# Constants and features first, table activation on zeros, edge terms in the first graph's banks, relation weights' low halves on VectorE, and new orders on five engines

**Trace summary.** One profiled execution on the slowest core, in us unless ns is written; L12 is line 12 of the kernel. 1 busy time (PEld: TensorE's weight loads), 2 busy tenths in 40 slices (PEclk: granted clock), 3 DMA queues, 4 the chain that ended last, 5 costly groups with the idle time before them and its releaser, 6 DMA issues.

```text
span 131.8 us, 2219 instructions; the slowest of 8 cores (128.1 to 131.8 us)
## 1 busy us (share of the span) xinstructions
PE 109.8 (83%) x729; PEld 67.3 (51%) x729; DVE 95.5 (72%) x284; ACT 81.7 (62%) x179; POOL 70.8 (54%) x119
## 2 busy tenths in 40 slices
PE   0976999899869999999959679699999999999120
PEld 0916744665337544644635147578984548553000
DVE  4005957999999998898699928853392729986992
ACT  0059679980577987688485495577778655353802
POOL 6048974999167039833733418898769634400000
PEclk9999999999999999999999999999999999999955
DMA  2898999930000000000000000000000000000022
GB/s 53 195 290 262 339 321 362 304 152 2 0 2 0 0 5 0 0 0 0 0 5 2 0 0 0 0 5 0 0 5 0 0 0 0 2 5 0 4 78 80
DMA packets 4716, 8.15 MB, mean 62 GB/s; under 512 B 320, under 2 KB 2624, under 8 KB 4576
## 3 DMA queue, kind: packets, MB, share of 16 engines
q1 hardware_dynamic: 4704, 8.00, 19.8%
HBM read 7.48 MB, written 0.52 MB: 61 GB/s over the span
## 4 chain that ended last, share of the span: by engine, by line
PE 63%; DVE 14%; ACT 7%; DMA 5%; issue 4%; POOL 3%; SPq 1%; DVEq 0%; POOLq 0%; ACTq 0%
PE psum L1374 19%; PE psum L1369 6%; PE psum L1370 6%; PE psum L1364 5%; DMA const_sb<-in_consts_dram 5%; PE psum L1365 4%; PE psum L1413 3%; PE psum L1434 3%; DVE stats L1023 3%; PE psum L1360 2%; PE psum L1359 2%; PE psum L1358 2%; PE psum L1387 2%; ACT pair_hi L614 1%; PE psum L1764 1%
## 5 line engine op out<-in xcount | busy, mean ns | idle before, releaser
L383 POOL TENSOR_TENSOR w_lo<-w_raw,w_hi 128x544 f16<-128x544 f32 (+4 forms) x9 | 12.1, 1349 | 11.3 <-ACT w_raw L614 11.3
L383 POOL TENSOR_TENSOR a_lo<-a_in,a_hi 128x512 f16<-128x512 f32 x8 | 10.2, 1271 | 7.2 <-ACT a_hi L614 7.2
L1370 PE MATMUL psum<-h_hi,w_lo 128*128 128x256 f16 (+1 forms) x52 | 11.7, 272 | 0.0
L1369 PE MATMUL psum<-h_hi,w_hi 128*128 128x256 f16 (+1 forms) x52 | 11.7, 273 | 0.0
L614 ACT ACTIVATE pair_hi<-psum 128x256 f16<-128x256 f32 (+1 forms) x15 | 6.8, 477 | 7.0 <-PE psum L1374 5.8
L1364 PE MATMUL psum<-at_hi,pair_hi 128*128 128x512 f16 x24 | 9.1, 380 | 0.7 <-ACT pair_hi L742 0.5
L1374 PE MATMUL psum<-at_hi,pair_lo 128*128 128x512 f16 x32 | 9.2, 379 | 0.0
L1212 DVE SCALAR_TENSOR_TENSOR a_in<-psum,at_in 128x512 f32<-128x512 f32 x8 | 5.4, 687 | 5.2 <-ACT psum L830 5.0
L1365 PE MATMUL psum<-at_lo,pair_hi 128*128 128x512 f16 x24 | 9.1, 379 | 0.0
L1091 DVE TENSOR_REDUCE row<-psum 128x128 f32<-128x896 f32 x8 | 8.7, 1084 | 0.2
L728 ACT ACTIVATE pair_hi<-row,shift,rstd 128x128 f16<-128x128 f32 x16 | 6.6, 482 | 3.0 <-DVE shift L1066 3.0
(11 more groups left out here) (249 smaller groups left out, 370.3 us busy)
## 6 DMA issues: line engine op xcount, KB each, us to landing
w_raw<-in_weights_dram SPq DMA_DIRECT2D x1, 2050.0 KB, 15.2
at_in<-in_adjT_dram SPq DMA_DIRECT2D x4, 512.0 KB, 10.2
a_in<-in_adj_dram SPq DMA_DIRECT2D x2, 512.0 KB, 11.6
bias_sb<-in_biases_dram SPq DMA_DIRECT2D x1, 578.0 KB, 11.7
row<-in_x_dram SPq DMA_DIRECT2D x2, 256.0 KB, 11.0
out_dram<-row SPq DMA_DIRECT2D x4, 128.0 KB, 1.9
w_raw<-in_weights_dram SPq DMA_DIRECT2D x1, 448.0 KB, 10.9
row<-in_xT_dram SPq DMA_DIRECT2D x1, 256.0 KB, 12.6
```

The lines of the kernel that those rows point to most:

```text
L383: return nc.gpsimd.tensor_tensor(dst, src, hi, ALU.subtract)
L1369: nc.tensor.matmul(dst, weights[0], hi, start=start, stop=False)
L1370: nc.tensor.matmul(dst, weights[1], hi, start=False, stop=False)
```

**Starting point.**

| | before |
|---|---|
| median of 3 runs | 134.19 us (133.79 to 134.37) |
| the profiled execution | 133.57 us |
| its span on the slowest core (core 3) | 131.8 us |
| spans of the 8 cores | 128.1 to 131.8 us |
| TensorE busy | 109.8 us (83%) |
| VectorE busy | 95.5 us (72%) |
| ScalarE busy | 81.7 us (62%) |
| GpSimd busy | 70.8 us (54%) |

**Reference program.**

```python
# layer 0: 7 relations: A, A, shift, their transposes, identity; W is (7, 128 + 16, 128)
HW = einsum('bnf,rfo->rbno', x, W[:, :F]) + einsum('rd,rdo->ro', W_edges, W[:, F:])[:, None, None, :]
out = max over r of (A_r @ HW_r) + b
x = layernorm(x + out)
# layer 1: batch norm, two graph convolutions with leaky relu and a skip convolution
# layer 2: (1 + eps) * x + adj @ x, then 128 -> 256 relu -> 128
# layer 3: convolutions of 1 and 17 taps, messages through exp(-distance), then a GRU cell
```

**Change tried.** The queue of loads has the constants and the features of graph 0 ahead of the adjacency, and the two remaining adjacency loads of graph 1 ahead of the biases. The edge terms go to banks 0 and 1 of graph 0. So the transposes of the adjacency no longer wait for `rel_rows_done`; the first products into those banks do. ScalarE no longer writes the scaled copy of the relations' weights; VectorE makes their low halves in one instruction with the scale in it, in place of GpSimd. A Tanh on one column of zeros is added to ScalarE's list, as its fourth stage. The lists of all five engines are new, to the end of the kernel.

```diff
             run([
-                (edges_load, 0), (edges_load, 1), (at_load, 0, 0), (consts_load,), (at_load, 0, 1), (x_load, 0),
-                (w_rel_load,), (w_gcn_load,), (biases_load,), (a_load, 1, 0), (at_load, 1, 0), (x_load, 1),
-                (at_load, 1, 1), (xT_load, 1), (a_load, 1, 1), (w_back_load,), (result_store, 0, 0),
+                (edges_load, 0), (edges_load, 1), (consts_load,), (x_load, 0), (at_load, 0, 0), (at_load, 0, 1),
+                (w_rel_load,), (a_load, 1, 0), (w_gcn_load,), (a_load, 1, 1), (x_load, 1), (at_load, 1, 0),
+                (at_load, 1, 1), (biases_load,), (xT_load, 1), (w_back_load,), (result_store, 0, 0),
...
-            def w_rel_lo():
-                pool.wait_ge(s["w_rel_scaled"], 1)
-                lo_part(w_lo[:, 0:NRELW], w_raw[:, 0:NRELW], w_hi[:, 0:NRELW]).then_inc(s["w_rel_lo_done"], 1)
...
+            def tables():
+                act.wait_ge(s["zeros_done"], 1)
+                nc.scalar.activation(first_use[:], zeros[:, 0:1], ACT.Tanh)
...
-            def w_rel_scaled():
-
-                act.wait_ge(s["w_rel_hi_done"], 1)
-                hi_from(w_raw[:, 0:NRELW], w_raw[:, 0:NRELW], SW).then_inc(s["w_rel_scaled"], 1)
...
-                first, second = graph[1].bank[2], graph[1].bank[3]
+                first, second = graph[0].bank[0], graph[0].bank[1]
...
-                (relation_rows,), (at_hi, 0, 0), (at_hi, 0, 1), (x_hi, 0), (a_hi, 0, 0), (xT_hi, 0), (w_rel_hi,),
-                (a_hi, 0, 1), (ax_hi, 0), (w_rel_scaled,), (sum_rows, 0), (a_hi, 1, 0), (bias_rows,), (atx_hi, 0),
...
+                (relation_rows,), (xT_hi, 0), (x_hi, 0), (tables,), (at_hi, 0, 0), (at_hi, 0, 1), (a_hi, 0, 0),
+                (w_rel_hi,), (a_hi, 0, 1), (a_hi, 1, 0), (sum_rows, 0), (ax_hi, 0), (a_hi, 1, 1), (atx_hi, 0),
...
+            def w_rel_lo():
+                dve.wait_ge(s["w_rel_hi_done"], 1)
+                lo_from(w_lo[:, 0:NRELW], w_raw[:, 0:NRELW], w_hi[:, 0:NRELW], SW).then_inc(s["w_rel_lo_done"], 1)
...
-                (pads,), (zero_products,), (relation_rows_hi,), (at_lo, 0, 0), (relation_ranks,), (x_lo_first,),
-                (at_lo, 0, 1), (a_lo, 0, 0), (xT_lo_first,), (sum_cols, 0), (ax_lo, 0), (a_lo, 0, 1), (sum_tiles, 0),
...
+                (zero_products,), (relation_rows_hi,), (xT_lo_first,), (x_lo_first,), (relation_ranks,),
+                (at_lo, 0, 0), (pads,), (at_lo, 0, 1), (a_lo, 0, 0), (w_rel_lo,), (sum_cols, 0), (a_lo, 0, 1),
+                (sum_tiles, 0), (ax_lo, 0), (a_lo, 1, 0), (atx_lo, 0), (a_lo, 1, 1), (relation_max, 0, 0),
...
-                    nc.tensor.matmul(graph[1].bank[2 + r // 4][:, (r % 4) * C:(r % 4 + 1) * C], edge_f_sb[:, r],
+                    nc.tensor.matmul(graph[0].bank[r // 4][:, (r % 4) * C:(r % 4 + 1) * C], edge_f_sb[:, r],
...
             def transpose_at(half):
...
-                pe.wait_ge(s["rel_rows_done"], 1)
...
             def adjacency_x(g, half):
...
+                elif half == 0:
+                    pe.wait_ge(s["rel_rows_done"], 1)
...
-                (edge_terms,), (warm_up, 1), (warm_up, 4), (transpose_at, 0), (transpose_at, 1), (warm_up, 2),
-                (transpose_x,), (adjacency_x, 0, 0), (adjacency_x, 0, 1), (warm_up, 3), (adjacency_x_lo, 0, 0),
...
+                (warm_up, 1), (warm_up, 4), (edge_terms,), (warm_up, 2), (transpose_x,), (warm_up, 2), (warm_up, 3),
+                (warm_up, 1), (transpose_at, 0), (transpose_at, 1), (warm_up, 2), (adjacency_x, 0, 0),
...
```

More of the change, by code:

```diff
@@ L165, in adj_resnorm @@
         zeros = sb("zeros", [P, N], F16)
+        first_use = sb("first_use", [P, 1])
         psum = ctx.enter_context(nc.psum_tensor("psum", [P, 4 * GRAPHS, N], F32))
@@ L261, in adj_resnorm @@
             zeros_done memsets_done ones_done idents_done vectors_done edge_psum rel_rows_done rank_rel_done w_rel_hi_done
-            w_rel_scaled w_rel_lo_done shift_psum bias_rows_done shift_rows_done shift_rows_hi_done rank_rows_done
+            w_rel_lo_done shift_psum bias_rows_done shift_rows_done shift_rows_hi_done rank_rows_done
             gcn_folded w_gcn_hi_done w_gcn_lo_done rank_gcn_done diag_done rank_out_done
@@ L598, in _ @@
             run([
[L599 to L605, removed]
+                (constants,), (vectors,), (idents,), (x_scaled_last,), (gin_diagonal,), (x_lo_last,), (x_and_bias, 0),
+                (xT_lo_last,), (gcn_fold,), (w_gcn_lo,), (x_and_bias, 1), (weights_lo, 0), (last_biases,),
+                (weights_lo, 1), (weights_lo, 2), (weights_lo, 3), (weights_lo, 4), (hidden_lo_first, 0),
+                (weights_lo, 5), (sums_of_taps, 0), (weights_lo, 6), (hidden_lo_first, 1), (features, 0), (h1_lo, 0),
+                (sums_of_taps, 1), (h1_sum, 0), (tap_sums_lo, 0), (tap_sums_lo, 1), (x3T_and_shift, 0),
+                (h1_sum_lo, 0), (features, 1), (h1_sum, 1), (kernel_lo, 0, 0), (h1_lo, 1), (h1_sum_lo, 1),
+                (kernel_lo, 0, 1), (kernel_lo, 0, 2), (kernel_lo, 0, 3), (kernel_lo, 1, 0), (x3T_and_shift, 1),
                 (kernel_lo, 1, 1), (kernel_lo, 1, 2), (kernel_lo, 1, 3)])
@@ L897, in _ @@
[L897 to L911, removed]
@@ L912, in _ @@
-                (gru_reset, 1, 0), (gru_reset, 1, 1), (gru_update, 1), (gru_cand, 1, 0), (gru_cand, 1, 1),
-                (result_first, 0), (result_rest, 0), (result_first, 1), (result_rest, 1)])
+                (relation_rows,), (xT_hi, 0), (x_hi, 0), (tables,), (at_hi, 0, 0), (at_hi, 0, 1), (a_hi, 0, 0),
+                (w_rel_hi,), (a_hi, 0, 1), (a_hi, 1, 0), (sum_rows, 0), (ax_hi, 0), (a_hi, 1, 1), (atx_hi, 0),
+                (x_hi, 1), (at_hi, 1, 0), (at_hi, 1, 1), (bias_rows,), (xT_hi, 1), (atx_hi, 1), (xT_scaled_last,),
@@ new lines, in _ @@
+                (sum_rows, 1), (ax_hi, 1), (w_gcn_hi,), (shift_rows_hi,), (w_back_hi, 0), (x1_hi, 0), (w_back_hi, 1),
+                (w_back_scaled, 0), (rank_gcn_tiles,), (w_back_hi, 2), (p1_hi, 0, 0), (p1_hi, 0, 1), (w_back_hi, 3),
+                (w_back_hi, 4), (g1_hi, 0, 0), (g1, 0, 0), (g1_hi, 0, 1), (g1, 0, 1), (p2_hi, 0, 0), (p2_hi, 0, 1),
+                (x1_hi, 1), (w_back_hi, 5), (relu2, 0, 0), (relu2, 0, 1), (p1_hi, 1, 0), (p1_hi, 1, 1),
+                (w_back_scaled, 1), (g1_hi, 1, 0), (g1, 1, 0), (g1_hi, 1, 1), (g1, 1, 1), (w_back_scaled, 2),
@@ new lines, in _ @@
+                (x2_hi, 0), (p2_hi, 1, 0), (w_back_scaled, 3), (p2_hi, 1, 1), (w_back_hi, 6), (agg_hi, 0),
+                (relu2, 1, 0), (relu2, 1, 1), (w_back_scaled, 4), (hidden, 0, 0), (hidden_hi, 0, 0), (hidden, 0, 1),
+                (hidden_hi, 0, 1), (x2_hi, 1), (w_back_scaled, 5), (w_back_scaled, 6), (agg_hi, 1), (x3_first, 0),
+                (hidden, 1, 0), (x3T_hi, 0), (hidden, 1, 1), (hidden_hi, 1, 0), (hidden_hi, 1, 1), (features, 0),
+                (h1_hi, 0), (h1, 0), (x3_first, 1), (tap_sums_hi, 0), (x3T_copy, 0), (tap_sums_hi, 1), (left_rows, 0),
@@ new lines, in _ @@
+                (x3T_hi, 1), (h1_sum_hi, 0), (distance_exp, 0, 0), (distance_exp, 0, 1), (features, 1), (h1_hi, 1),
+                (h1, 1), (distance_exp, 0, 2), (kernel_hi, 0, 0), (distance_exp, 0, 3), (left_rows, 1), (x3T_copy, 1),
+                (h1_sum_hi, 1), (kernel_hi, 0, 1), (kernel_hi, 0, 2), (kernel_hi, 0, 3), (distance_exp, 1, 0),
+                (msg, 0), (msg_hi, 0), (distance_exp, 1, 1), (kernel_hi, 1, 0), (gru_hidden, 0), (xc_hi, 0),
+                (distance_exp, 1, 2), (kernel_hi, 1, 1), (distance_exp, 1, 3), (kernel_hi, 1, 2), (nmp_hi, 0),
@@ L917, in _ @@
+                (kernel_hi, 1, 3), (xc_hi, 1), (msg_hi, 1), (gru_reset, 0, 0), (gru_reset, 0, 1), (msg, 1),
+                (gru_cand, 0, 0), (gru_cand, 0, 1), (gru_update, 0), (gru_hidden, 1), (nmp_hi, 1), (gru_reset, 1, 0),
+                (gru_reset, 1, 1), (gru_update, 1), (gru_cand, 1, 0), (gru_cand, 1, 1), (result_first, 0),
+                (result_rest, 0), (result_first, 1), (result_rest, 1)])
         @block.vector
@@ L1311, in _ @@
             run([
-                (pads,), (zero_products,), (relation_rows_hi,), (at_lo, 0, 0), (relation_ranks,), (x_lo_first,),
-                (at_lo, 0, 1), (a_lo, 0, 0), (xT_lo_first,), (sum_cols, 0), (ax_lo, 0), (a_lo, 0, 1), (sum_tiles, 0),
-                (a_lo, 1, 0), (atx_lo, 0), (shift_rows,), (at_lo, 1, 0), (relation_max, 0, 0), (relation_max, 0, 1),
-                (at_lo, 1, 1), (relation_max, 0, 2), (a_lo, 1, 1), (sum_cols, 1), (relation_max, 0, 3),
-                (relation_sum_first, 0), (relation_sum_last, 0), (norm_variance, 0, 0), (sum_tiles, 1),
@@ L1317, in _ @@
[L1317 to L1331, removed]
@@ L1332, in _ @@
-                (norm_root, 0, 2, 6), (agg_lo, 1), (x3_last, 0), (x3T_lo, 0), (hidden_lo_last, 1), (y3, 1),
-                (y3_stats, 1), (norm_variance, 1, 2), (norm_root, 1, 2, 0), (norm_root, 1, 2, 1),
-                (norm_root, 1, 2, 2), (norm_root, 1, 2, 3), (norm_root, 1, 2, 4), (norm_root, 1, 2, 5),
```

(99 more changed lines are left out.)

3 lines of the change are left out of this document (removed).

**Forecast.** It took the chain from the late constants through table load, relation rows and transposes to bound the first 24 us; 134.2 less 2.3 for the front and 0.3 for later lists gave 131.6 us, range 129.6 to 133.9 us.

**Outcome.** Faster: a run takes 1.6% less time than it did.

| | before | after |
|---|---|---|
| median | 133.99 us (133.66 to 134.37, 4 runs) | 131.74 us (131.25 to 132.29, 4 runs) |
| the profiled execution | 133.57 us | 131.25 us |
| spans of the 8 cores | 128.1 to 131.8 us | 128.1 to 129.5 us |

The three runs of the kernel before that were shown ahead of the prediction are among the four here. The ratio is 0.9842 with a 95% interval of 0.9808 to 0.9876, so the change makes the kernel 2.25 us faster. The table's last line already says where to look: the fastest core stands still at 128.1 us, and only the slowest ones come down.

A forecast was written before the change was run, and what follows sets the result against it.

The forecast's parts named there:

- the chain from the constants bounds the front: First 24 us: constants issued at 2.08 us land 6.06 us later, then table load, relation rows and the waiting transposes.
- an earlier front keeps its full worth to the end: Behind the front: work that starts earlier is worth its full shift, if the later lists are no worse.
- The first relation product at 22.2 us, 2.3 us sooner: End of the front: the first relation product, at 24.51 us before, starts near 22.2 us, 2.3 us off the chain.
- The last low half of graph 0's adjacency on VectorE: VectorE in the front: this step, ending at 22.42 us before, ends near 20.0 us.
- The table load about 1.5 us sooner: Start of the kernel: relation rows wait for edge products ending near 6.7 us, so the table load starts 1.5 us sooner.
- The reading of one core as the kernel: Whole kernel: one chain and one 2.3 us shift of its first relation product were counted for the kernel's time.
- What the wait costs: Front: an earlier start was counted as worth its full shift, 2.3 us off the chain.
- The Tanh on zeros counted as nothing: ScalarE, front: the Tanh stands behind the relation rows and gains nothing; the table load stays at the first activation.
- VectorE's added low half as hidden: VectorE, front: one more low half, near 1.15 us, in a stretch where it idles about 3 us.
- 0.3 us for the lists behind the front: Behind the front: new lists gain 0.3 us, since they move small pieces between engines that are already full.

**Why the prediction was right.**

The forecast was 131.6 us in a range of 129.6 to 133.9 us; measured were 131.74 us, a ratio to before of 0.9842 (0.9808 to 0.9876). The main cause: in the kernel before, TensorE's transposes of the adjacency waited for the relation rows, and these for the constants, which on some cores landed near 8.1 us instead of 6.2 us. On those cores the first relation product came at 24.1 to 24.5 us instead of 20.6 to 21.3 us, and the span was 131.4 to 131.8 us instead of 128.1 to 129.1 us. The slowest core is the metric. The change takes that wait away, and all spans of the profiled execution lie at 128.1 to 129.5 us. Moving the load of the constants alone, in the kernel before, gave 131.77 us beside 133.42 us; moving the banks of the edge terms alone gave 132.04 us beside the same 133.42 us; the whole change, measured again with these kernels, gave 131.68 us beside 133.38 us. So either edit alone brings most of the gain.

- **That the chain from the constants bounds the front, and that an earlier front keeps its full worth to the end.** Right. From the first relation product to the end a core takes about 107 to 108 us in both kernels, early or late.
- **The first relation product at 22.2 us, 2.3 us sooner.** It came at 22.11 us on the slowest core, 2.40 us sooner. That the two agree is partly luck, for they are two different cores: core 3, on which the forecast was counted, had it at 21.12 us, 3.39 us sooner, and core 7, now the slowest, at 22.11 us because its features landed late. The last low half of graph 0's adjacency on VectorE, forecast to end near 20.0 us, ended at 19.71 us (18.49 + 1.22).
- **The table load about 1.5 us sooner, since the relation rows would wait for the edge products.** This step was mis-sized. The table load does not stand behind the edge products. It started at 4.41 us instead of 8.21 us, 3.8 us sooner, and was over before they ended; the rows started at 6.81 us, 2.7 us sooner. The surplus was not handed on: on the slowest core the features landed at 8.54 us and held up their transposes by 0.9 us, six products of zeros follow, and the transposes of the adjacency started at 12.06 us, later than the 10.96 us of before.
- **The reading of one core as the kernel.** The forecast took the slowest core for all. On the four cores with early constants the change brought nothing: their first relation product went from 20.6 to 21.3 us before to 21.0 to 22.0 us after, and their spans from 128.1 to 129.1 us before to 128.1 to 129.4 us after. The prediction's sum holds because it was made for the core that sets the time.
- **What the wait costs.** The forecast counted a wait as a shift. It was a shift of 2.15 us and then 1.88 us of slower work, between the slowest and the fastest core of the kernel before: from the first transpose of the adjacency to the first product of adjacency and features TensorE took 5.15 us behind its idle time and 3.27 us without it (1.5 us apart in the mean of four and four cores). With nine more products of zeros put into the wait, and nothing else changed, the kernel took 132.39 us beside 133.38 us, ratio 0.9930 (0.9906 to 0.9953).
- **The Tanh on zeros counted as nothing, and VectorE's added low half as hidden.** In effect right: the Tanh took 0.19 us at 10.75 us, behind the relation rows, and the table load stayed with the first activation. The low half took 1.08 us on VectorE (forecast 1.15 us, though 1.22 us for 1024 columns makes 1.07 us for 896). It was not free, though: VectorE was busy 7.97 of 8 us from 16 to 24 us, and the chain runs through it there. All of the change beside the constants and the banks can't be told from nothing: 131.68 us against 131.75 us for the kernel before with these two edits alone, ratios 0.9868 and 0.9894 with intervals that overlap.
- **0.3 us for the lists behind the front.** This term is not shown. From the first relation product to the end the medians are 107.3 us before and 107.15 us after. The new lists finish the first norm of graph 0 some 2 us sooner (ScalarE starts on it at 35.7 us instead of 37.8 us, on cores whose first relation products are 0.3 us apart the other way), but the same step of graph 1 comes at 48.1 us against 47.5 us, and the spans are 128.5 and 128.4 us. The gain on one graph was lost again on the other. What they are worth alone stays open: with the lists of before set behind the new front the kernel took 133.56 us beside 133.42 us, but by a slowdown that neither kernel has. VectorE's steps that apply the first norm took 2.17 to 2.19 us instead of 1.11 us on every core, and those of graph 1 2.75 to 2.76 us instead of 1.32 us, while GpSimd worked beside them.

**What to carry to other kernels.**

Where the slowest of several cores is the metric, look at every core first: if the spans fall into groups, line up the same instructions of a core of each group and find the first that differs. A small load that many things hang on goes ahead of large ones, and a scratch bank goes where nothing early waits for it; either alone brought most of the gain here, and a second cure for the same wait brought nothing that could be told from noise. A wait of TensorE near the start cost up to about twice its length here, so price it by the work behind it as well, and fill it if it can't be removed.
